# Last stage of a graph network with experts: one of four weighted adds moves from VectorE to ScalarE and GpSimd

### Which function is being tuned?

```python
x = x + gnn(layernorm(x))                      # x1, 6250 x 256, f32
xn = layernorm(x)
scores = gat_scores(xn)                        # 6250 x 4
topk_s, topk_i = top_k(scores, 2)
w = softmax(topk_s)
out = 0
for ei in range(4):
    g = where(topk_i == ei, w, 0).sum(-1)      # the gates
    hh = gelu(xn @ W1[ei] + b1[ei])
    out = out + g[..., None] * (hh @ W2[ei] + b2[ei])   # last stage: gate times y[ei]
x = x + out                                             # last stage: added to x1
```

### What was edited?

ScalarE multiplies the first expert's block by its gate, in place. GpSimd adds that block to x1, in place. VectorE does the other three experts as before, and starts on a turn when GpSimd has added all seven of its blocks. SyncE's code is unchanged, except that a turn now counts 21 operations of VectorE instead of 28.

```diff
-            added, paced = sem("added"), sem("paced")
+            added, paced, scaled_y, x_added = sem("added"), sem("paced"), sem("scaled_y"), sem("x_added")
             y_out, last_out = [sem(f"y_out{i}") for i in range(4)], sem("last_out")
-            A = NE * SO
+            A = (NE - 1) * SO
             PARTS = 1 + NE
+
+            @block.scalar
+            def _(act):
+                for t in range(G7):
+                    slot = out_slots[t % 4]
+                    act.wait_ge(y_in[t % 4], (t // 4 + 1) * (16 * PARTS))
+                    for u in range(SO):
+                        y0 = slot[:, SO + u, :]
+                        act.mul(y0, y0, gates[:, t * SO + u, 0:1]).then_inc(scaled_y, 1)
+
+            @block.gpsimd
+            def _(pool):
+                for t in range(G7):
+                    slot = out_slots[t % 4]
+                    for u in range(SO):
+                        pool.wait_ge(scaled_y, t * SO + u + 1)
+                        to = slot[:, u, :]
+                        pool.tensor_tensor(to, to, slot[:, SO + u, :], ALU.add).then_inc(x_added, 1)
...
                 for t in range(G7):
                     slot = out_slots[t % 4]
                     dve.wait_ge(y_in[t % 4], (t // 4 + 1) * (16 * PARTS))
-                    for e in range(NE):
+                    dve.wait_ge(x_added, (t + 1) * SO)
+                    for e in range(1, NE):
                         for u in range(SO):

-                            wait(dve, added, t * A + (e * SO + u - (SO - 1)))
+                            if e > 1:
+                                dve.wait_ge(added, t * A + ((e - 1) * SO + u - (SO - 1)))
                             to = slot[:, u, :]
                             dve.scalar_tensor_tensor(to, slot[:, (1 + e) * SO + u, :], gates[:, t * SO + u, e:e + 1], to,
                                                      ALU.mult, ALU.add).then_inc(added, 1)
```

### What does the profiler show before the change?

The page is one execution under the profiler, slowest core; times in us unless marked ns, Lnnn a source line. Parts: engine busy times, 40 slices in busy tenths (PEclk is TensorE's granted clock), DMA queues, the critical chain, the costliest instruction groups (busy, mean ns, idle before and its releaser), DMA issues. The chain is left out here.

```text
span 6537.3 us, 110635 instructions
## 1 busy us (share of the span) xinstructions
PE 4898.5 (75%) x39613; PEld 3947.2 (60%) x39614; DVE 2835.2 (43%) x7426; ACT 2228.6 (34%) x3239; POOL 2284.7 (35%) x2286
## 2 busy tenths in 40 slices
PE   6447777747899999889999987999947999940000
PEld 5424444436788888778888876888844566520000
DVE  8856666657677777644334432111121111101116
ACT  1135565623434443444343344333311332310000
POOL 0010000000244544325454430000017777777761
PEclk9965555556999999999999999999968999975555
DMA  0024334331322232232332224333332222241114
GB/s 15 15 70 172 162 157 177 157 124 44 88 79 76 79 81 76 65 87 76 79 80 78 76 66 140 114 114 118 116 77 46 53 58 62 47 119 17 17 44 126
DMA packets 295039, 563.56 MB, mean 86 GB/s; under 512 B 81568, under 2 KB 202142, under 8 KB 287885
## 3 DMA queue, kind: packets, MB, share of 16 engines
q1 hardware_dynamic: 216926, 514.14, 24.4%
q0 software_dynamic: 75440, 31.86, 3.9%
q10 hardware_dynamic: 2304, 12.58, 0.5%
HBM read 315.30 MB, written 243.46 MB: 85 GB/s over the span
## 5 line engine op out<-in xcount | busy, mean ns | idle before, releaser
L1304 PE MATMUL psum<-arena 128*128 128x256 bf16 x21609 | 2488.6, 273 | 103.8 <-ACT arena L1320 103.8
L1304 PEld LDWEIGHTS psum<-arena 128*128 128x128 bf16 x21609 | 2070.6, 98 | 344.1 <-ACT arena L1320 108.2
L692 POOL DMA_INDIRECT sorted<-arena x1024 | 1023.3, 999 | 2478.6 <-POOLq L690 1477.0
L1825 POOL DMA_INDIRECT arena<-table,arena x1024 | 1078.5, 1053 | 311.9 <-issue 311.9
L1320 ACT COPY arena<-arena 128x1568 bf16<-128x1568 bf16 x588 | 867.0, 1499 | 525.5 <-PE psum L1304 339.5
L989 ACT CAST arena<-psum 128x1568 f32 x392 | 574.3, 1465 | 425.5 <-PE psum L975 425.5
L968 PE MATMUL psum<-arena 128*128 128x196 bf16 x3136 | 617.9, 354 | 0.7 <-DVE arena L942 0.7
L1889 DVE COPY arena<-arena 128x4 f32<-128x4 f32 x16 | 3.0, 185 | 993.4 <-DMA arena<-table,arena 993.4
L656 DVE TENSOR_TENSOR arena<-psum,arena 128x392 f32<-128x392 f32 x128 | 72.5, 567 | 817.9 <-PE psum L615 817.9
L968 PEld LDWEIGHTS psum<-arena 128*128 128x128 bf16 x3136 | 354.8, 122 | 114.5 <-DVE arena L942 0.8
L939 DVE TENSOR_TENSOR arena<-arena 128x1024 bf16<-128x1024 bf16 x392 | 271.4, 692 | 336.6 <-PE psum L968 335.3
(11 more groups left out here) (322 smaller groups left out, 5101.7 us busy)
## 6 DMA issues: line engine op xcount, KB each, us to landing
arena<-adjacency SPq DMA_DIRECT2D x588, 392.0 KB, 3.3
adjacency<-arena SPq DMA_DIRECT2D x49, 3136.0 KB, 8.9
y_dram<-arena SPq DMA_DIRECT2D x196, 128.0 KB, 1.7
arena<-y_dram SPq DMA_DIRECT2D x28, 896.0 KB, 11.5
table<-arena SPq DMA_DIRECT2D x21, 896.0 KB
sorted<-arena POOLq DMA_INDIRECT x1024
arena<-table,arena POOLq DMA_INDIRECT x1024, 2.4
sums<-arena ACTq DMA_DIRECT2D x16, 768.0 KB, 3.4
```

The costliest lines, as they stand in the source:

```text
L692: pool.indirect_dma_start(out=rows[:, :], out_offset=bass.IndirectOffsetOnAxis(ap=row_u[:, r:r + 1], axis=0), in_=stage[:, r, :], in_offse ...
L1304: last = pe.matmul(to, cells_bf[:, s_ * NB + c, :], part[:, c, :], start=c == 0 and i == 0, stop=c == NB - 1 and i == 2)
L1825: pool.indirect_dma_start(out=slot_of(i)[:, r, 0:EW], out_offset=None, in_=table2[:, :], in_offset=bass.IndirectOffsetOnAxis(ap=idx2_all[: ...
```

### How long did it take before?

| | |
|---|---|
| time, median of 3 runs | 6543.31 us (6541.57 to 6543.66) |
| the profiled execution: its own time / its span | 6539.14 us / 6537.3 us |
| busy in the whole span: PE, DVE, ACT, POOL | 4898.5, 2835.2, 2228.6, 2284.7 us |
| the 196 operations of L2195 on DVE (last stage): busy | 77.8 us |
| ACT and POOL busy from 6451 to 6538 us | 0.00 and 0.00 us |
| DMA between 6440 and 6538 us, mean | 206 GB/s |

### What happened to the run time?

The kernel needs nearly the same time, 0.24% more.

The changed kernel takes 6556.87 us (median of 15 runs, 6549.54 to 6562.91) against 6541.16 us (15 runs, 6534.87 to 6545.91): 15.7 us more, ratio 1.0024 with a 95% interval of 1.0017 to 1.0032. The profiled execution after has a span of 6555.0 us. That is 17.7 us above the span before, of which 2.0 us arise ahead of the last stage (its last gates operation starts at 6452.21 instead of 6450.19 us). All comparisons inside the stage therefore count from that operation.

What follows compares the result with a forecast made beforehand. It took VectorE as the last stage's apparent bound, with transfers as tight. Two longer chains, 5 us, plus up to 14.7 us of waits for adds made 20 us, taken as 17: 6560 us, range 6546 to 6570.

Steps and rivals of the forecast that it cites:

- transfers, and not VectorE, set the middle: Last stage, first store to turn 6's release: rounds of stores and fetches take 56.1 us, as tight as VectorE's work.
- quicker middle turns can buy at most the 0.75 us for which VectorE idled: Middle turns of the last stage: VectorE idled only 0.75 us before turn 6's release, so shortening them gains at most that.
- the case for a faster end: Last stage: GpSimd's add takes its 0.33 us floor, nothing collides, the 0.75 us idle goes; 6542.5 us; faster given 0.02.
- the first and last turn gain a chain of 2.5 us each: First and last turn: multiply 0.5, seven adds 4.9, VectorE 8.3, together 13.7 us; 2.5 more each, 5 us for both.
- the engines exclude each other while GpSimd runs ahead: VectorE's turn 0, beside GpSimd's adds for turns 1 to 3: each of 21 operations waits for an add, up to 14.7 us.
- the discount: On the waits in VectorE's turn 0: the total of 20 us is taken as 17, since some adds will overlap.
- its largest term: VectorE's turn 0: waits for GpSimd's adds before the first store, 21 x 0.7 = up to 14.7 us.

### Why was the prediction right or wrong?

The measured outcome, 15.7 us slower where 17 were forecast, has one main cause: GpSimd's adds for later turns run beside VectorE's first turn and stretch it from 8.4 to 18.1 us, and every store and fetch of the stage hangs on the end of that turn. That is 9.7 of the 15.7 us; the rest is the longer chain of the first and of the last turn, 2.7 us each, and 0.4 us between them. With ScalarE's multiplies left as they were and only the adds of turns 1 to 3 moved back to VectorE, the first turn fell to 8.40 us and the kernel took 5.9 us more than before instead of 15.7. With those adds replaced by fills that only write, VectorE's first turn stayed at 8.4 us too.

- **That transfers, and not VectorE, set the middle: right for this kernel.** From the first store to the data of turn 6 there were 56.06 us before and 56.46 after, though a turn of VectorE had become 2.8 us shorter. It is no free pass, though: with only turns 2 to 5 moved, and VectorE doing turns 0, 1 and 6 alone, nothing was gained either; the kernel took 3.5 us more (interval of the ratio 0.9999 to 1.0018, not clear of noise), and in its trace the stage was 4.35 us longer. Waits for held-off adds and alternating operations, 16.1 us, cost VectorE more than the 11.1 us of work that had left it, and so the last turn came to wait for it.
- **That quicker middle turns can buy at most the 0.75 us for which VectorE idled: true as a bound, but misread as a gain in the case for a faster end.** It is time in which VectorE waited for a DMA, so it is room for VectorE to take longer, and no gain from taking less. With turns 2.8 us shorter the middle became 0.40 us longer and not 0.75 shorter, and with only turns 2 to 5 moved 5.0 us more on VectorE made the stage 4.35 us longer.
- **That the first and last turn gain a chain of 2.5 us each: right, within a fifth.** The last turn got 2.71 us longer. Without adds beside it the first got 2.71 us longer as well. The estimates behind it held: an add on GpSimd 4.83/7 = 0.69 us (0.7 was taken), the multiply with its hand-over 6454.09 - 6453.50 = 0.59 us (0.5 was taken).
- **That the engines exclude each other while GpSimd runs ahead: right in kind, the term mis-sized.** The prediction let each of 21 operations wait for a whole add, 14.7 us, and took 12 of them. The 12 was a guess, as no row showed the two engines together. It was 9.7 us, 0.46 an add, and no operation of that turn escaped (each took 844 to 944 ns): a pair of one add and one operation takes about 0.86 us, less than the 0.69 + 0.40 us of the two one after the other. With 9.7 in place of 12 the forecast's 17 us come to about 15. So the time fell inside the range of 6546 to 6570 us by the mechanism that was named, while the discount that brought its largest term near was in part luck.
- **The way to a faster end** needed adds of 0.33 us and no collision. An add took 0.69 us, and they collided.

The Trainium skill, "SBUF — State Buffer", section "Who interferes with whom", says that a VectorE instruction with two SBUF inputs contends with a GpSimd instruction that reads SBUF, and not with one that only writes it. The runs agree on both halves: 936 ns for VectorE's operation beside adds, 480 ns beside fills. The Trainium skill, "SBUF — State Buffer", section "SBUF: two separate sides", says that the engine which starts first gets the shared ports for the whole instruction and the other fully blocks. Here the measurement decides, and it is less simple: a pair that alternates overlaps by some 0.2 us, and with the adds of a turn started two operations into VectorE's turn before, an add that was held off lay 8.0 us across 19 operations of VectorE, not across one.

### What carries over to other kernels?

Work that leaves VectorE for GpSimd was not off VectorE's hands here, where both engines read two operands from SBUF: each add that alternated with a VectorE operation took 0.46 us back, more than the 0.396 us that an operation itself had cost there. Where a stage's transfers start from the end of its first piece of work, count what a change adds in front of that end, and keep helpers from running ahead beside it. The 0.75 us for which VectorE idled ahead of a DMA's data was room for it to be slower, not time to be gained: shorter turns in the middle bought nothing here (56.06 us before, 56.46 after).

### What did the runs show of the hardware that was not expected?

The collision has two forms. In the first, adds and VectorE's operations alternate, one to one, at 0.46 to 0.47 us lost to VectorE an add. It was seen where the first add of a series came before VectorE's stream (operations without a pause) or about 1 us into it, and it then went on for the whole series, 21 adds and 18.1 us in the changed kernel. In the second, the first add is held off and VectorE keeps its pace. It was seen where that add came 4.1 us or more into the stream: single adds show 4.8, 8.0 and 10.8 us in the traces, until VectorE paused. A pause was not always needed. In the kernel where VectorE did the plain adds of turns 1 to 3 itself, an add that came 29.1 us into the stream got in 3.6 us later, at VectorE's first multiply-add after seven plain adds, and the rest of its series alternated. At 4.1 us it made no difference whether GpSimd had been idle before or busy with fills. What in the chip decides between the two forms was not found.
